# A three-pass graph kernel: gathers for a pass's first unit issued before the last rows are stored, and a fourth unit gathered from the raw input

## What was changed

Two parts. First, in the second and third pass the gathers of unit 0 wait for all rows but those of the last three units (`LATE`). Indices that point at rows from the first late node on are replaced by a row of zeros (`NOWHERE`); zeros now fill more of the tables' ends ahead of the first pass. The late rows are then added to the gathered ones: ScalarE makes one-hots of the source numbers against the late nodes, TensorE multiplies them with the late rows, which are kept in SBUF (a buffer of its own for the last unit), and VectorE adds the products. Second, four units in place of three are gathered from the input. The source logits of the third and fourth are made on TensorE behind the sums of units 0 and 1, in place of ahead of all sums. The diff is cut to its core.

```diff
-    RAW = 3
+    RAW = 4
+
+    LATE = 3
+    NOWHERE = 2 * NT - 1
+    ZEROED = (P + LATE * W) // 4
+    assert 4 * ZEROED == P + LATE * W and ZEROED <= P
...
-        raw_bank = (bank_s, bank_c, bank_h)
+        raw_bank = (bank_s, bank_c, bank_e[:, 640:640 + G * H], bank_e[:, 704:704 + G * H])
+        raw_turned_late = (bank_c[0:D, 0:4 * P], bank_h[0:D, 0:4 * P])
+
+        def raw_turned_of(r):
+            return (raw_turned if r < 6 else raw_turned_late)[r % 2]
...
+        src_wide = prob3[0][0:W, :, :].rearrange("p c d -> p (c d)").bitcast(I32)
+        fix_away = prob3[1][0:W, :, :].rearrange("p c d -> p (c d)")
+        fix_banks = ((psum[:, 512:512 + 7 * HALF], bank_s[:, 0:5 * HALF]),
+                     (psum[:, 512:1024], bank_s[:, 0:512], bank_h[:, 0:512]))
+        fix_chunks = ((0, 7, G), (0, 4, 8, G))
+
+        def row_of(c):
+            return row_end if c.at_least(NU - 1) else row[c.k]
+
+        def row3_of(c):
+            return row3_end if c.at_least(NU - 1) else row3[c.k]
...
-                if p > 0:
-                    pool.wait_ge(row_stored, 32 * NU * p)
                 for c in units(pool):
                     n = NU * p + c.u
+                    if p > 0 and c.below(2):
+                        pool.wait_ge(row_stored, 32 * (NU * p if c.at_least(1) else NU * p - LATE))
+                        pool.sem_inc(go, 1)
...
+            def early_indices(p, table, done):
+
+                nc.vector.tensor_copy(idx_f[:, p - 1, :], table[:, 0, :]).then_inc(prep_step, 1)
+                dve.wait_ge(prep_step, done + 1)
+                nc.vector.tensor_scalar(idx_far[:, p - 1, :], idx_f[:, p - 1, :], fix_two[:, 0:1], float(NOWHERE),
+                                        ALU.is_ge, ALU.mult).then_inc(prep_step, 1)
+                dve.wait_ge(prep_step, done + 2)
+                nc.vector.tensor_tensor(idx_early[:, p - 1, :], idx_f[:, p - 1, :], idx_far[:, p - 1, :], ALU.max).then_inc(idx_made, 1)
...
+            def late_nodes():
+
+                dve.wait_ge(end_in, 32)
+                nc.vector.tensor_copy(end_f[:, :], end_i[:, :]).then_inc(prep_step, 1)
+                dve.wait_ge(prep_step, 64)
+                nc.vector.tensor_scalar(end_row[:, :], end_f[:, :], row_no[:, 0:1], None, ALU.add).then_inc(prep_step, 1)
+                nc.vector.tensor_scalar(fix_two[:, :], end_f[:, 0:1], 2.0, None, ALU.mult).then_inc(prep_step, 1)
+                dve.wait_ge(prep_step, 66)
+                nc.vector.tensor_tensor(fix_far[:, :], end_row[:, 0:LATE - 1], end_f[:, 1:LATE], ALU.is_ge).then_inc(prep_step, 1)
+                nc.vector.tensor_copy(fix_row[:, LATE - 1:LATE], end_row[:, LATE - 1:LATE]).then_inc(prep_step, 1)
+                dve.wait_ge(prep_step, 68)
+                nc.vector.scalar_tensor_tensor(out=fix_row[:, 0:LATE - 1], in0=fix_far[:, :], scalar=4.0 * OUTSIDE,
+                                               in1=end_row[:, 0:LATE - 1], op0=ALU.mult, op1=ALU.add).then_inc(prep_step, 1)
...
+            def add_late(p):
+
+                rows_0 = rows_of[p]
+                dve.wait_ge(first_in[0], first_landed(p, unit(0)))
+                dve.wait_ge(rows_in[0], rest_landed(p, unit(0)))
+                dve.wait_ge(fix_made, p)
+                for bank, j0, j1 in zip(fix_banks[p - 1], fix_chunks[p - 1], fix_chunks[p - 1][1:]):
+                    nc.vector.tensor_tensor(rows_0[:, j0:j1, :], rows_0[:, j0:j1, :],
+                                            bank.rearrange("p (j c) -> p j c", j=j1 - j0), ALU.add).then_inc(fixed, 1)
...
+                    runs_of_edges()
+                    dve.wait_ge(runs_made, 2 * RUNS * RUNS + 3)
+                    early_indices(2, idx_run, 76)
+                    add_late(p)
...
+            def stage_early(p):
+                act.wait_ge(idx_made, 4 + p)
+                nc.scalar.activation(idx_now[:, 0, :], idx_early[:, p - 1, :], ACT.Copy).then_inc(idx_staged, 1)
...
+            def late_one_hots(p, w):
+
+                done = 2 * (LATE * p + w)
+                if p == 0 and w == 0:
+                    act.wait_ge(end_in, 32)
+                    act.wait_ge(prep_step, 73)
+                else:
+                    act.wait_ge(fix_ready, done)
+                if p == 1 and w == 0:
+                    act.wait_ge(fix_made, 1)
+                edges = src_wide if p == 0 else src_wide.rearrange("k (i j a) -> k j i a", i=RUNS, a=QUAD)
+                nc.scalar.activation(fix_away if p == 0 else fix_away.rearrange("k (j i a) -> k j i a", i=RUNS, a=QUAD),
+                                     edges, ACT.Abs, bias=fix_bias[0:W, w:w + 1]).then_inc(fix_ready, 1)
+                act.wait_ge(fix_ready, done + 1)
+                nc.scalar.activation(fix_hot[:, w, :], fix_away, ACT.Relu, bias=ones[0:W, 0:1], scale=-1.0).then_inc(fix_ready, 1)
...
                 if p == 0:
-                    for u in range(RAW):
-                        raw_coefs(u)
+                    raw_coefs(0)
+                    raw_coefs(1)
+                    act.wait_ge(x_kept, NXG + 2)
...
+                    if p == 0 and c.below(RAW - 2):
+                        raw_coefs(c.u + 2)
+                        act.wait_ge(x_kept, NXG + c.u + 3)
                     strip_of(p, c.plus(1))
...
+                    for w in range(LATE):
+                        if c.at_least(NU - 10 + 2 * w) and c.below(NU - 9 + 2 * w):
+                            late_one_hots(p, w)
                 a, b, c, d = [unit(u) for u in range(TAIL, NU)]
+                stage_early(p + 1)
...
+            def late_rows(p):
+
+                n = NU * (p + 1)
+                pe.wait_ge(fix_ready, 2 * LATE * (p + 1))
+                pe.wait_ge(sums_kept, n)
+                pe.wait_ge(row_kept_v, n)
+                pe.wait_ge(row_kept_a, n)
+                for w in range(LATE):
+                    c = unit(NU - LATE + w)
+                    late = row_of(c)[:, HALF:2 * HALF] if p == 0 else row3_of(c)[:, 2 * D:4 * D]
+                    for bank, j0, j1 in zip(fix_banks[p], fix_chunks[p], fix_chunks[p][1:]):
+                        at = bank.rearrange("p (j c) -> p j c", j=j1 - j0)
+                        for j in range(j0, j1):
+                            done = nc.tensor.matmul(at[:, j - j0, :], fix_hot[:, w, P * j:P * j + P], late, start=w == 0 and j == j0, stop=w == LATE - 1,
+                                                    skip_group_check=True)
+                done.then_inc(fix_made, 1)
...
+                    if p == 0 and c.below(RAW - 2):
+                        sums_of(n, c)
+                        raw_coefs(c.u + 2)
+                        pe.wait_ge(x_kept, NXG + c.u + 3)
                     if not c.below(2):
                         extend_row(p, c.plus(-2))
                     fronts(p, c.plus(1))
                     if not c.below(1):
                         heads(p, n - 1, c.plus(-1))
                     mosts(n + 1, c.plus(1))
-                    sums_of(n, c)
+                    if p == 1 or not c.below(RAW - 2):
+                        sums_of(n, c)
                     if not c.below(1):
                         turn_row(p, c.plus(-1))
...
+                late_rows(p)
```

More of the change, by code:

```diff
@@ L200, in build @@
         low_i = sb("low_i", [1, NU + 1], I32)
-        end_i = sb("end_i", [P, 2], I32)
-        end_f = sb("end_f", [P, 2])
+        end_i = sb("end_i", [P, LATE], I32)
+        end_f = sb("end_f", [P, LATE])
         end_at = sb("end_at", [P, 2], I32)
-        end_row = sb("end_row", [P, 2])
-        end_far = sb("end_far", [P, 1])
+        end_row = sb("end_row", [P, LATE])
+        fix_far = sb("fix_far", [P, LATE - 1])
+        fix_row = sb("fix_row", [P, LATE])
+        fix_bias = sb("fix_bias", [P, LATE])
+        fix_two = sb("fix_two", [P, 1])
+        idx_f = sb("idx_f", [P, 2, G])
+        idx_far = sb("idx_far", [P, 2, G])
+        idx_early = sb("idx_early", [P, 2, G], I32)
         pad_i = sb("pad_i", [P, 11], I32)
@@ L227, in build @@
         row = [sb(f"row{k}", [W, 2 * HALF]) for k in range(2)]
+        row_end = sb("row_end", [W, 2 * HALF])
         stat = [sb(f"stat{k}", [W, 6]) for k in range(2)]
@@ L293, in build @@
         row3 = [sb_late(f"row3{k}", [W, 4 * D]) for k in range(2)]
+        row3_end = sb_late("row3_end", [W, 4 * D])
         rel_run = sb_late("rel_run", [P, NU, G])
@@ L301, in build @@
         mix = [sb_late(f"mix{k}", [W, D]) for k in range(2)]
+        with nc.sbuf_tensor("fix_hot", [W, LATE, UE], F32) as fix_hot:
+            pass
         SMAX = H + H * (D + 1)
@@ L379, in build @@
         src_in = sem("src_in")
-        dst_copied = sem("dst_copied")
+        fills_out = sem("fills_out")
         dst_in = sem("dst_in")
@@ L394, in build @@
         coef_kept = sem("coef_kept")
-        table1_out = sem("table1_out")
+        fix_ready = sem("fix_ready")
         prep_step = sem("prep_step")
@@ L409, in build @@
         rel_kept = sem("rel_kept")
-        end_ready = sem("end_ready")
```

(99 more changed lines are left out.)

## What the kernel has to compute

```
def gat(x, W, att_src, att_dst, b):
    xw = (x @ W).reshape(n, 4, 64)
    a_src, a_dst = einsum(xw, att_src), einsum(xw, att_dst)
    logits = leaky_relu(a_src[src] + a_dst[dst], 0.2)
    ex = exp(logits - segment_max(logits, dst)[dst])
    alpha = ex / (segment_sum(ex, dst)[dst] + 1e-16)
    return segment_sum(xw[src] * alpha, dst).mean(heads) + b

h = relu(gat(x, W1, ...) + x @ lW1 + lb1)
x = layernorm(x + gat(h, W2, ...) + h @ lW2 + lb2)

ef  = concat(x[src], x[dst])
att = relu(ef @ W_lin.T + b_lin)
ex  = exp(att - segment_max(att, dst)[dst])
new = segment_sum(ex / segment_sum(ex, dst)[dst] * ef, dst)
out = layernorm(x + new @ W_out.T + b_out)
```

## Where the time went without the edit

| what | value |
|---|---|
| time, median of 3 | 5965.5 us |
| profiled execution, its own time | 5967.59 us |
| span of the profiled execution | 5965.8 us |
| GpSimd (POOL) busy | 4437.4 us, 74% |
| TensorE (PE) busy | 3912.9 us, 66% |
| VectorE (DVE) busy | 3693.1 us, 62% |
| ScalarE (ACT) busy | 2953.9 us, 50% |
| gathers from the tables | 4653, mean 944 ns |
| gathers from the input | 36 |
| fp32 products of the third pass, 128x112 (L2240) | mean 408 ns |
| one-hots on ScalarE, 112x1536, two steps (L1719, L1721) | mean 1557 and 1568 ns |
| share of the chain that ended last: gathers / issue | 73% / 24% |

### Profiler output for the unedited kernel

One profiled execution on the slowest core, in us unless ns is written; L12 is line 12 of the kernel. 1 busy time (PEld: TensorE's weight loads), 2 busy tenths in 40 slices (PEclk: granted clock), 3 DMA queues, 4 the chain that ended last, 5 costly groups with the idle time before them and its releaser, 6 DMA issues.

```text
span 5965.8 us, 86680 instructions
## 1 busy us (share of the span) xinstructions
PE 3912.9 (66%) x21983; PEld 3591.8 (60%) x21983; DVE 3693.1 (62%) x9515; ACT 2953.9 (50%) x5691; POOL 4437.4 (74%) x4701
## 2 busy tenths in 40 slices
PE   6655555555555466666666666657777777777776
PEld 5555555555555455555555555547777777777776
DVE  5544444444444555555555555558888888888888
ACT  3333333333333355555555555546666666666665
POOL 6777777777777677777777777767777777777775
PEclk7666665666556655656565656655565555555555
DMA  7322222222222223222232222223333333333332
GB/s 166 71 63 63 63 63 63 63 63 63 63 63 63 55 67 66 66 66 66 66 66 66 66 66 66 66 62 90 90 90 90 89 90 89 90 89 90 89 90 65
DMA packets 329060, 444.76 MB, mean 75 GB/s; under 512 B 138906, under 2 KB 230454, under 8 KB 328400
## 3 DMA queue, kind: packets, MB, share of 16 engines
q0 software_dynamic: 150112, 217.85, 18.1%
q10 hardware_dynamic: 25824, 132.87, 7.1%
q1 hardware_dynamic: 153040, 93.06, 6.1%
HBM read 407.90 MB, written 39.55 MB: 75 GB/s over the span
## 4 chain that ended last, share of the span: by engine, by line
POOL 73%; issue 24%; DVE 1%; DMA 1%; POOLq 1%; PE 0%; ACT 0%; ACTq 0%; SPq 0%; DVEq 0%
POOL rows L1086 73%; DMA x_bias<-in_L_gnn_lb 0%; DMA tab<-x_tab 0%; POOLq L1073 0%; PE psum L2034 0%; DMA rows<-tab,idx_now 0%; POOLq L1081 0%; PE psum L2141 0%; POOLq L1084 0%; DMA tab<-row 0%; PE psum L2240 0%; POOLq L552 0%; DVE mix L1423 0%; POOLq L1079 0%; POOLq L1085 0%
## 5 line engine op out<-in xcount | busy, mean ns | idle before, releaser
L1086 POOL DMA_INDIRECT rows<-tab,idx_now x4653 | 4392.8, 944 | 1477.4 <-issue 1417.3
L2129 PE MATMUL psum<-share,rows 128*65 128x132 f32 (+10 forms) x6240 | 1174.1, 379 | 0.0
L1338 DVE TENSOR_TENSOR_SCAN psum<-cut,psum 48x224 f32<-48x224 bf16 (+3 forms) x524 | 450.2, 882 | 1089.2 <-PE psum L2100 1072.9
L2129 PEld LDWEIGHTS psum<-share,rows 128*65 128x65 f32 x6240 | 1088.3, 222 | 6.4
L2100 PE MATMUL psum<-ident,strip 128*48 128x128 f32 (+1 forms) x786 | 208.9, 403 | 1062.8 <-ACT strip L1743 1062.6
L2224 PE MATMUL psum<-own,hot_t 112*128 112x64 f32 x3126 | 649.6, 401 | 321.9 <-DVE mix L1575 303.6
L2224 PEld LDWEIGHTS psum<-own,hot_t 112*128 112x128 f32 x3126 | 627.9, 310 | 347.2 <-issue 242.2
L2100 PEld LDWEIGHTS psum<-ident,strip 128*48 128x48 f32 (+1 forms) x786 | 83.0, 133 | 1148.5 <-issue 1135.3
L2240 PE MATMUL psum<-hot,prob 128*128 128x112 f32 x3120 | 666.0, 408 | 11.0 <-DVE prob L1569 11.0
L2240 PEld LDWEIGHTS psum<-hot,prob 128*128 128x128 f32 x3120 | 646.9, 319 | 11.2 <-DVE prob L1569 11.2
L1719 ACT ACTIVATE away<-rel_t,minus_row 112x1536 f32<-112x1536 bf16 (+1 forms) x393 | 611.8, 1557 | 22.0 <-DMA rel_t<-rel_row 15.5
(11 more groups left out here) (253 smaller groups left out, 5534.2 us busy)
## 6 DMA issues: line engine op xcount, KB each, us to landing
rel_t<-rel_row ACTq DMA_DIRECT2D x128, 672.0 KB
rows<-tab,idx_now POOLq DMA_INDIRECT x4653, 2.5
rel_t<-rel_runs ACTq DMA_DIRECT2D x64, 672.0 KB
own<-tab SPq DMA_DIRECT2D x262, 63.0 KB
cut<-cut_row SPq DMA_DIRECT2D x130, 120.2 KB
tab<-row SPq DMA_DIRECT2D x131, 112.0 KB
tab<-row SPq DMA_DIRECT2D x131, 63.0 KB
own<-tab SPq DMA_DIRECT2D x131, 56.0 KB
```

Of the source, the lines that this page charges most:

```text
L1086: nc.gpsimd.indirect_dma_start(rows_of[p][:, G * c.s + j, 0:D] if raw else rows_of[p][:, G * c.s + j, :], None, x if raw else halves[p], b ...
L1338: done = nc.vector.tensor_tensor_scan(running, cuts[:, 0:-1], values, NEG, ALU.add, ALU.max)
L2129: done = nc.tensor.matmul(summed[:, :, LO[j]:HI[j]], rows_g[:, at + j, 0:D + 1], of[:, j, :, 0:SUBS[j]], start=not opened, stop=j == chunk ...
```

## Timing with the edit

Run time stayed within half a per cent, down by 0.38%.

| kernel | median us | runs, lowest to highest | ratio to the kernel before, 95% interval |
|---|---|---|---|
| before | 5965.76 | 8, 5964.9 to 5967.96 | |
| with the change | 5944.01 | 8, 5940.04 to 5945.48 | 0.9962 (0.9951 to 0.9972) |

The change gains 21.8 us, 0.36%, where 37 were forecast. Their spans differ by 25.4 us.

The account below looks back on a forecast made before the run. GpSimd's gathers were taken to bound every pass, so only its waits could shrink: 8 us at the start plus 13.8 and 15.0 us at the changes of pass, 37 us off 5965.5, giving 5929 us, range 5921 to 5941.

Parts of the forecast that it names:

- What bounds the kernel: Every pass: GpSimd's gathers, 15.0 us per unit of twelve; only its waits of 47.8 us and 12.4 us can shrink.
- The changes of pass: Between passes: early gathers of unit 0 fill GpSimd's waits, saving 13.8 us at the first and 15.0 us at the second.
- The late products beside the gathers: After each change of pass: 36 products for late rows, some 14 us on TensorE, run beside unit 1's gathers.
- The start: First pass: the fourth raw unit's gathers fill the 12.4 us wait for the first table; net 8 us gained.
- The bound of one block: At the start: new waiting at most about 8 us, 4 allowed; a raw unit's logits take 8.1 us on TensorE.
- the forecast's way to end slower: Late products and deferred logits hold the ring at all three starts over 20 us each, giving 5985 us; slower 0.02.
- The range: Whole kernel: 5921 to 5941 us around 5929 us; faster by over 0.2% given 0.95.

## Afterwards

### Why the prediction was right and where it was wrong

**What bounds the kernel: right.** GpSimd issues one gather every 1.248 us in all three passes, before and after, and its busy time did not move (4437.4 and 4437.5 us). Only its waits could change: 47.8 us at the two changes of pass and 12.4 us for the first table.

**The changes of pass: right, and nearly to size.** The forecast was that the twelve gathers of a pass's first unit start as soon as the fourth-last row store of the pass before has landed and so save 13.8 us at the first change and 15.0 us at the second. From the last gather of a pass to unit 1 of the next it took 23.2 us in place of 36.0 (12.8 saved) and 27.6 in place of 43.7 (16.1 saved): 28.9 us beside 28.8. At the first change the early gathers began 6.6 us after the last one, ended about 1 us before the last row was stored, and that store let GpSimd go on 23.2 us after the pass's last gather; in the kernel before it did so after 20.9. With these early gathers alone, without the fourth unit from the input, the kernel took 5942.8 us, the same as the whole change (5944.0) within the intervals: this part is where the gain came from.

**The late products beside the gathers: right.** The products that add the last rows to the early gathered ones took 15.8 and 11.1 us on TensorE, at granted clocks of 0.50 (1.2 GHz, the lower level) and 0.74 (a mean over both levels, 1.2 and 2.4 GHz), where 14 were estimated. GpSimd waited for none of it, with five more units free in its ring.

**The start: wrong, and this is the step that failed.** The prediction said that a fourth unit gathered from the input fills the 12.4 us of waiting, and allowed 4 us of new waiting "out of at most about 8", since a raw block, the making of one such unit's source logits, takes 8.1 us on TensorE. Measured were 15.6 us of new waiting between 60 and 160 us: GpSimd stood for 12.6 and 3.6 us, of which 0.3 each pass between any two gathers, until ScalarE had copied the index numbers of units 6 and 7. The 12.4 us gained were lost again and some more. The first gather of unit 9 came at 164.0 us, before at 160.8. With the fourth unit from the input alone, without early gathers, the kernel took 5966.4 us beside 5966.9, with 14.5 us of the same waits.

The bound of one block was the mistake: it priced only the work moved, and left out that two ends moved towards each other. The price of the work was even too high: the two blocks behind the first sums took 5.9 us each at granted clocks of 0.77 and 0.76, those ahead of the first sums 8.1 us at 0.50. GpSimd would have asked for unit 6 12.4 us earlier (it could have begun at 103.5, right behind unit 5, which fills the ring of six; before it began at 115.86), and the index copy that lets it go on came 7.7 us later (114.79, before 107.09). The 7.7 us can be laid out: TensorE's first raw block began 5.1 us later (76.63, before 71.50) behind a wait for the head weights' load; one block of 8.1 us went from ahead of the first sums; a block of 6 us and unit 0's sums of 4.8 us now stand ahead of unit 1's logits, on which the copy follows: 5.1 - 8.1 + 6 + 4.8 = 7.8. Smaller shifts in between, each of 1 us or less, about cancel. In the kernel before, the copy was done 8.6 us ahead of the gather that needs it, of which 0.8 us is what passes between such a copy and the gather behind it, so 7.8 us were slack; 12.4 + 7.7 - 7.8 = 12.3 us is the first wait, and 3.3 us more came before unit 7 in the same way. Of the forecast's way to end slower, a ring held for over 20 us at all three starts of a pass, only the first start came near, with these 15.6 us.

**Main cause of the measured outcome, as shown:** the 21.8 us are the gain at the two changes of pass; the start gave nothing, because the engines behind GpSimd delivered the first units' index copies and, right behind them, sums too late for gathers that ran 12 us ahead. With the head weights loaded earlier, so that the raw blocks began 12.6 us sooner, the changed kernel took 5932.9 us. With the index copies moved ahead of the raw blocks it took 5938.2 us, an interval that overlaps with that of the change, and GpSimd then waited 10 us for the sums of units 1 and 2. With both it took 5930.4 us, with no such wait left. That this is close to the 5929 forecast for the change is in part luck: in its trace the start gained 12.2 us and the changes of pass 24.6, where the forecast had 8 and 28.8. The kernel before with the earlier loads took 5963.8 us beside 5967.4, an interval that holds no change, so only a smaller part of that recovery is a gain of the loads by themselves.

**The range** (5921 to 5941) missed by 3 us. Of the 15 us between 5929 and 5944.0 the start accounts for 11.2 in the traces (8 us gained in the forecast, 3.2 lost as measured). Most of the other 3.8 us, 3.3, is the difference between the profiled pair of executions, 25.1 us apart, and the medians, 21.8 apart.

**The head weights' later landing,** 5.1 us, has two parts in the traces. TensorE's wait for these loads ended, with the early gathers alone and with the fourth unit from the input alone:

```profile
70.16 0.31 PE L2142 MATMUL psum<-ident,w_lin_in 64*64 64x64 f32 x1 [9.25 <-DMA w_heads<-in_L_gnn_W]
...
71.86 0.31 PE L2050 MATMUL psum<-ident,w_lin_in 64*64 64x64 f32 x1 [15.01 <-DMA w_heads<-in_L_gnn_W]
```

From the issue of the loads to the end of the wait it took 8.3 us before (60.59 to 68.86) and 7.8 with the early gathers alone (from 62.41), but 12.0 with the fourth unit alone (from 59.90) and 11.7 with the whole change (62.29 to 74.03). So some 3.5 us go with the fourth unit and 1.7 with a later issue, which came with the early gathers' part. Each figure is of one traced execution.

**What stays open:** why the loads land later with the fourth unit; twelve more gathers from the input ran at the same time, which was not tried by itself. And which of the waits varies from run to run (5940.0 to 5945.5 us) was not followed.

### What to carry to other kernels

When a wait of the bounding engine is filled, list everything that lets it go on through its ring, at its new earlier times, and compare with when each of them comes: slack that hid a late copy before is used up by the very time gained. Bound the new waiting by the gain plus the delay less the old slack, not by the length of the work that was moved. And a release signal (here a copy of 0.20 us) should stand in its engine's order ahead of long work that it does not need; here that brought the gathers of unit 9 forward by 4.4 us, and by 5.6 with the earlier loads.

### What the runs showed of the hardware

A gather's landing is not its end in the profile. With the change the gather that begins at 1976.55 us, the first of the first pass's last unit, is busy for 0.94 us, but the chain of waits gives it:

```profile
1976.55 2.56 DMA rows<-tab,idx_now
```

The Trainium skill, page "Perfetto Trace Analysis", section "DMA Instruction — SWDGE (GPSIMD)", says that the profiler's end for such a transfer is when its descriptors are written, not when the data has moved; this trace agrees, with 0.94 against 2.56 us.

In the first 80 us some gathers take up to 2.5 us in place of 0.94 (13 over 1.02 us in the kernel before, 9.5 us in all above 0.94; 6.6 us in the kernel before with the head weights loaded earlier); later ones hardly ever do. What slows them was not tried.

One profiled execution, of the kernel with the early gathers alone, ran its gathers at 1.2506 to 1.2508 us each in place of 1.2483 to 1.2489, in all three passes. Over the 4550 gathers from unit 9 on, without the changes of pass, that is 10 us, and it took 5951.67 us where the other four took 5940.5 to 5943.1. A small pace difference of the bounding engine so weighs as much as half of this change, and in this trace only the gather pace tells it from a lost gain. What slowed it is not known.
